# GpSimd's sums over keys by head, and VectorE's row maxima ahead of the rotation's additions

## The chip, the cores and the metric

One Trainium2 chip, 8 cores. Each core runs the same program on the same tokens, and only the last part is divided: each core then takes its own tile of 128 positions of every batch. The metric is the device time in microseconds (us) of the slowest core, the median of the runs; less is better. The engines of a core are TensorE (PE, its weight loads PEld), VectorE (DVE), ScalarE (ACT), GpSimd (POOL) and SyncE (SP), whose queue issues all DMAs here. Each engine works through its own list in order and waits at semaphores.

## The reference, cut to what matters

The first of four layers sets the time that is spoken of here: causal attention over 4 batches of 1024 tokens, 128 wide, with 16 heads of 64 and rotary embedding. Behind it come a gated feed-forward layer, a second attention and a layer with a mixture of experts.

```python
q, k, v = (einsum('btd,od->bto', x, w) for w in (wq, wk, wv))   # then split into 16 heads of 64
q, k = apply_rotary_emb(q, cos, sin), apply_rotary_emb(k, cos, sin)
scores = einsum('bhid,bhjd->bhij', q, k) * 64 ** -0.5
probs = softmax(where(causal, scores, -inf), axis=-1)
out = einsum('bhij,bhjd->bhid', probs, v)
x = x + layernorm(einsum('btd,od->bto', out, wo))
```

## The kernel before

The attention runs over 32 pairs of heads (4 batches of 8 pairs), `g` from 0 to 31, in a software pipeline. While pair `g` is attended, `g + 1` and `g + 2` get their row maxima, and `g + 2` and `g + 3` their projections and rotation. A pair has 8 tiles `kt` of 128 keys. A core holds all scores of one tile for two heads transposed, keys on partitions and up to 1024 queries in a row, in two chunks `c` of 512.

TensorE's list, in `pair(g)`, sets the order of a pair: for each tile the scores of the next tile (L536), one or two "visits", and the product with the values (`weigh`, L560). A visit (`max_visit`, L495 to L503) computes a part of the scores once more, queries on partitions, so that VectorE can take row maxima; nine visits (VISITS, 0 to 8) make a pair, 5 to 8 of pair `g + 1` beside tiles 0 to 3 and 0 to 4 of pair `g + 2` beside tiles 4 to 6. Most use both banks of `ms`, visits 0, 1 and 3 a bank of scores, `st`. Between them, also in `ms`, stand the projections of queries and keys (`project`, L474; `j` = 0, 1 for the queries' chunks at the end of a pair, 2 and 3 for the keys' behind tiles 0 and 1), the sums over keys (`sum_keys`, L574), values, and the transpose of the maxima. `take` makes each use of a bank wait until its last reader has let it go.

VectorE's list is written out by hand. `turn(g, (step, j), ...)` is the rotation of chunk `j`: step 0 multiplies the projection in `ms` by cosines and sines into `extra` and frees the bank, step 1 shuffles partitions, step 2 adds the two products into `qs` or `ks` and raises `rope_done`. `visits(g, n)` takes the maxima of visit `n` (L1439) into `mxs`. All `tensor_tensor` of VectorE stand on one line of the profile, that of the helper `tt` (L1334). Behind visit 8 the maxima of both chunks are joined (128x8). Besides come the low parts of the queries, the reciprocals of the sums (L1451), and `scale_out`, which multiplies the output of the last pair by them (128x1024).

GpSimd sums the exponentials over the keys: `add_keys(g, kt)` adds tile `kt`, both heads at once, to `psum_keys` (L1206 for tile 1, behind a copy, L1205; L1212 for the others). It also computes the differences and low parts of the keys (L1189, L1190, L1196) and the inverse roots of the layer norms (L1183).

ScalarE takes the exponentials (L996) and, between them, copies (L943): the high part of the rotated keys behind the exponentials of tile 3, when all four additions have raised `rope_done`. SP loads the weights of pair `g + 3` at the same signal, ahead of the stores of the inverses.

VectorE's loop over the pairs, where the change lies:

```python
turn(g + 2, (1, 0), (2, 0))
...
visits(g + 1, 5)
turn(g + 2, (1, 1), (2, 1), (0, 2), (1, 2), (2, 2))
visits(g + 1, 6)
turn(g + 2, (0, 3), (1, 3), (2, 3))
visits(g + 1, 7)
...
visits(g + 1, 8)
visits(g + 2, 0)
```

Of the kernel before, what the change touches and what calls it, by code (L numbers as in the profile page):

```python
# [23 lines left out]
ALU = mybir.AluOpType  # L24
AX = mybir.AxisListType

P = 128
B, T, D = 4, 1024, 128
TILES = T // P
# [52 lines left out]
SPARE = 3  # L82
# [42 lines left out]
def unit(kt, c):  # L125

    return UNITS.index((kt, c))
# [12 lines left out]
def block_program(nc, x_in, early, masks, late, rope, wl0, wffn, wmoe, out):  # L140
    with ExitStack() as ctx:
        def sb(name, shape, dt=F32):
            return ctx.enter_context(nc.sbuf_tensor(name, shape, dt))

        def sem(name):
            return ctx.enter_context(nc.semaphore(name))
# [14 lines left out]
        mv = sb("mv", [P, TILES, 2])  # L161
        var = sb("var", [P, TILES])
        rstd = sb("rstd", [P, TILES])
        mxs = sb("mxs", [P, 2, 2, 2 * TILES])
        mx = mxs[:, 0]
        mrows = sb("mrows", [2 * TILES, P], F32R)
        rows = sb("rows", [P, P])
# [30 lines left out]
        def cut(a, n):  # L198
            return area[:, a:a + n]
# [5 lines left out]
        p0 = [p_area[:, 0], p_area[:, 1], p_more[:, 0]]  # L205
        psum_keys = cut(8192, 2 * T).rearrange("p (h t) -> p h t", h=2)
# [14 lines left out]
        at, col = {}, 0  # L221
# [59 lines left out]
        dve_own, pool_own, apart_sem = sem("dve_own"), sem("pool_own"), sem("apart")  # L281
# [4 lines left out]
        full_dve, full_act = sem("full_dve"), sem("full_act")  # L286
# [3 lines left out]
        mx_ready, rows_ready, xT_ready, values_ready = sem("mx_ready"), sem("rows_ready"), sem("xT_ready"), sem("values_ready")  # L290
        st_full, max_full = ([sem(name + str(h)) for h in range(2)] for name in ("st_full", "max_full"))
        exps, weighed, added = sem("exps"), sem("weighed"), sem("added")
# [126 lines left out]
        def _(pe):  # L419
# [88 lines left out]
            def maxima(g):  # L508
                to = take(0, by=(rows_ready, g + 1))
                pe.wait_ge(mx_ready, g + 1)  # L510
                nc.tensor.transpose(to[0:2 * TILES, 0:P], mxs[:, g % 2, 0, :], at["ident"]).then_inc(full_act, 1)

            def scores(g, kt, c):

# [52 lines left out]

            def sum_keys(g):

                pe.wait_ge(added, (TILES - 1) * (g + 1))  # L570
                to = take(1, by=(sums_ready, g + 1))
                for k in range(4):
                    h, c = divmod(k, 2)
                    mm = nc.tensor.matmul(to[32 * k:32 * k + 32, :], ones[:], psum_keys[:, h, c * CH:(c + 1) * CH],  # L574
                                          start=True, stop=True, skip_group_check=True)
                mm.then_inc(full_act, 1)
# [364 lines left out]
        def _(act):  # L941
# [42 lines left out]
            def exponentials(g, kt, c):  # L984

                a, z = max(c * CH, kt * P), (c + 1) * CH
                for h in range(2):
                    act.wait_ge(st_full[h], PER_PAIR * g + unit(kt, c) + 1)
                gone, tile = divmod(TILES * g + kt - SPARE, TILES)
                if gone >= 0:  # L990
                    if tile == TILES - 1:
                        act.wait_ge(av_full, 2 * (gone + 1))
                    else:
                        act.wait_ge(weighed, (TILES - 1) * gone + tile + 1)
                    act.wait_ge(added, (TILES - 1) * gone + max(tile, 1))
                nc.scalar.activation(p0[(TILES * g + kt) % SPARE][:, :, a:z], st_pair[c][:, :, a - c * CH:CH], ACT.Exp,  # L996
                                     scale=SCALE0).then_inc(exps, 1)

# [38 lines left out]
            done = Tally(ms_act)  # L1037
# [139 lines left out]
        def _(pool):  # L1177
            own, var_done = Tally(pool_own), Tally(var_ready)
# [16 lines left out]
                pool.wait_ge(dhi_done, g + 1)  # L1195
                nc.gpsimd.tensor_tensor(DL[g % 2], dk, DH[g % 2].bitcast(F32), ALU.subtract).then_inc(klo_done, 1)  # L1196

            def add_keys(g, kt):

                pool.wait_ge(exps, PER_PAIR * g + unit(kt, 0 if kt < 4 else 1) + 1)  # L1200
                this, before = (p0[(TILES * g + k) % SPARE] for k in (kt, kt - 1))
                if kt == 1:
                    if g > 0:
                        pool.wait_ge(sums_ready, g)
                    nc.gpsimd.tensor_copy(psum_keys[:, :, 0:P], before[:, :, 0:P]).then_inc(pool_own, own.up())  # L1205
                    done = nc.gpsimd.tensor_tensor(psum_keys[:, :, P:T], before[:, :, P:T], this[:, :, P:T], ALU.add)  # L1206
                else:
                    pool.wait_ge(added, (TILES - 1) * g + kt - 1)
                    if kt == TILES - 1:
                        pool.wait_ge(pool_own, own.seen())  # L1210
                    cols = slice(kt * P, T)
                    done = nc.gpsimd.tensor_tensor(psum_keys[:, :, cols], psum_keys[:, :, cols], this[:, :, cols],  # L1212
                                                   ALU.add)
                done.then_inc(added, 1)

            nc.gpsimd.memset(neghalf[:], -0.5).then_inc(pool_own, own.up())
# [18 lines left out]
            for g in range(ALL):  # L1235
                for kt in range(1, TILES):
                    if kt == 2 and (g > PAIRS and g % PAIRS in (2, 3) or g % PAIRS == PAIRS - 4 and batch_of(g) + 1 < B):

                        inverse_roots()
                    if kt == 6 and g + 2 < ALL:  # L1240
                        key_differences(g + 2)
                    add_keys(g, kt)
                if g + 2 < ALL:
                    key_low_parts(g + 2)

# [81 lines left out]
        def _(dve):  # L1327
            own, full = Tally(dve_own), Tally(full_dve)
# [4 lines left out]
            def tt(dst, a, b, op):  # L1333
                return nc.vector.tensor_tensor(dst, a, b, op)  # L1334
# [90 lines left out]
            def visits(g, *numbers):  # L1425

                if g >= ALL:
                    return
                columns = mxs[:, g % 2].rearrange("p c (h i) -> p c h i", h=2)
                for n in numbers:  # L1430
                    source = (st_pair[0] if n in ON_SCORES else ms_pair) if g > 0 else first_pairs[n % len(first_pairs)]
                    if n == 0 and g > 1:
                        dve.wait_ge(rows_ready, g - 1)
                    for h in range(2):
                        dve.wait_ge(max_full[h], len(VISITS) * g + n + 1)
                    off = 0
                    for i, c, width in VISITS[n]:
                        k = i % 4 if c else i
                        last = nc.vector.tensor_reduce(columns[:, c, :, k], source[:, :, off:off + width], AX.X, ALU.max)  # L1439
                        off += width  # L1440
                    last.then_inc(max_free if g > 0 else first_free, 1)
                if numbers[-1] == len(VISITS) - 1:
                    dve.wait_ge(*((max_free, len(VISITS) * g) if g > 0 else (first_free, len(VISITS))))
                    both = [columns[:, c, :, a:a + 4] for c, a in ((0, 4), (1, 0))]
                    tt(both[0], both[0], both[1], ALU.max).then_inc(mx_ready, 1)

            def invert_sums(g):
                dve.wait_ge(sums_loaded, 4 * DMAS * (g + 1))
# [46 lines left out]
            for g in range(ALL):  # L1495
                half_out = g > PAIRS and g % PAIRS in (2, 3)
                next_tokens = g % PAIRS == PAIRS - 4 and batch_of(g) + 1 < B
                turn(g + 2, (1, 0), (2, 0))
                if half_out:
                    attention_out(g % PAIRS - 2)  # L1500
                if next_tokens:
                    moments(TILES, lambda i: x_all[:, (batch_of(g) + 1) * TILES + i, :])
                visits(g + 1, 5)
                turn(g + 2, (1, 1), (2, 1), (0, 2), (1, 2), (2, 2))
                visits(g + 1, 6)
                turn(g + 2, (0, 3), (1, 3), (2, 3))
                visits(g + 1, 7)
                if g > 0:
                    invert_sums(g - 1)
                visits(g + 1, 8)  # L1510
                visits(g + 2, 0)
                if g + 2 < ALL:
                    query_low_parts(g + 2)
                visits(g + 2, 1, 2, 3, 4)
                if g > 0:
                    scale_out(g - 1)
                turn(g + 3, (0, 0), (0, 1))
                if half_out:
                    add_attention(batch_of(g) - 1, g % PAIRS - 2)
                if next_tokens:  # L1520
                    batch_tokens(batch_of(g) + 1, known=True)
# [114 lines left out]
            both = at["bias1"].rearrange("p (n k) -> p n k", k=2)  # L1636
# [80 lines left out]
            for half in range(2):  # L1717
                dve.wait_ge(ms_dve, read.next())
                last = tt(qkv[:, 2 * half:2 * half + 2, :], ms[:].rearrange("p (r c) -> p r c", r=2)[:, :, 0:3 * D],
                          at["bin"].unsqueeze(1).broadcast_to([P, 2, 3 * D]), ALU.add)  # L1720
# [4 lines left out]
            for s in range(B):  # L1725
                last = tt(prod[:, s], qkv[:, s, 0:D].unsqueeze(1).broadcast_to([P, B, D]), qkv[:, :, D:2 * D], ALU.mult)
# [43 lines left out]
            for e in range(EXPERTS):  # L1770
                dve.wait_ge(y_full, e + 1)
                for s in range(B):
                    a = acc[:, s * D:(s + 1) * D]
# [97 lines left out]
```

## Time and profile before

| | us |
|---|---|
| median of 3 runs | 1689.42 (1689.31 to 1689.72) |
| the profiled execution | 1688.93 |
| its span, slowest core (core 1) | 1687.1 |
| spans of the cores | 1671.3 to 1687.1 |
| busy PE, DVE, ACT, POOL | 1404.9, 1259.9, 668.4, 839.9 |

The span runs from the first to the last instruction of a core. Busy time is the sum of an engine's instructions, and an instruction that stands at a port counts as busy. In a row of the timeline the bracket at the end is the idle time ahead of the instruction and what ended it. The chain of waits is followed back from the last instruction; its "issue" is time in which an engine waited for nothing that the profile shows.

### The profile page before, as it was taken

How to read it: one execution, taken by the hardware profiler on the slowest of the kernel's cores; microseconds unless marked ns; L12 is line 12 of the kernel's file. 1: busy time of each engine (PE TensorE's matmuls, PEld its weight loads, DVE VectorE, ACT ScalarE, POOL GpSimd, SP SyncE). 2: the span in 40 equal slices, each digit the busy share in tenths (PEclk: the TensorE clock that was granted, in tenths of full speed). 3: DMA queues.
4: the chain of work that ended last, by engine and by line, in shares of the span. 5: the costliest groups of instructions: out<-in, count | busy, mean ns of one | idle time of the engine just before them, and what ended most of it. 6: DMA issues, size and time to landing. Idle time of an engine off the chain costs nothing.

```text
span 1687.1 us, 27359 instructions; the slowest of 8 cores (1671.3 to 1687.1 us)
## 1 busy us (share of the span) xinstructions
PE 1404.9 (83%) x10568; PEld 804.2 (48%) x10568; DVE 1259.9 (75%) x1954; ACT 668.4 (40%) x918; POOL 839.9 (50%) x461
## 2 busy tenths in 40 slices
PE   3689988899888898989889898899878677999286
PEld 2345544454554444555444455554455434555155
DVE  4778988888778788977888897888457776554523
ACT  1144444444334443433344443344411136666032
POOL 2266655666556656655665765575813443330000
PEclk8699999999999999999999999999989878999688
DMA  3000100001000000100000010010104000000000
GB/s 104 4 6 29 27 19 19 19 24 32 19 19 19 19 19 19 35 19 18 21 19 19 19 26 22 12 33 16 41 14 140 1 0 1 1 2 1 0 1 7
DMA packets 19969, 36.35 MB, mean 22 GB/s; under 512 B 3904, under 2 KB 13824, under 8 KB 19456
## 3 DMA queue, kind: packets, MB, share of 16 engines
q1 hardware_dynamic: 19840, 34.59, 7.3%
q8 instruction: 85, 1.39, 0.4%
q14 instruction: 44, 0.36, 0.1%
HBM read 33.50 MB, written 0.52 MB: 20 GB/s over the span
## 4 chain that ended last, share of the span: by engine, by line
PE 40%; DVE 40%; issue 13%; POOL 3%; ACT 2%; DMA 1%; DVEq 0%; SPq 0%; POOLq 0%; ACTq 0%
DVE mxs L1439 14%; PE av L560 6%; DVE extra L1334 6%; PE st L536 6%; PE ms L474 6%; DVE area L1334 5%; DVE ops L1334 3%; PE ms L587 3%; PE ms L495 3%; DVE area L1359 2%; DVE extra L1402 2%; PE ms L574 2%; PE ms L777 2%; PE st L886 2%; DVE stats L1345 2%
## 5 line engine op out<-in xcount | busy, mean ns | idle before, releaser
L996 ACT ACTIVATE area<-st 128x1024 f32<-128x1024 f32 (+3 forms) x256 | 201.0, 812 | 328.9 <-PE st L536 227.8
L1212 POOL TENSOR_TENSOR area<-area 128x1280 f32<-128x1280 f32 (+2 forms) x128 | 274.4, 2144 | 57.5 <-ACT area L996 50.1
L536 PE MATMUL st<-ops 64*128 64x512 f32 (+3 forms) x2304 | 291.4, 373 | 1.6 <-ACT p_more L996 1.2
L1439 DVE TENSOR_REDUCE mxs<-ms 128x2 f32<-128x1024 f32 (+3 forms) x283 | 236.5, 863 | 48.9 <-PE ms L503 43.1
L536 PEld LDWEIGHTS st<-ops 64*128 64x128 f32 x2304 | 203.8, 197 | 144.9 <-issue 109.8
L1334 DVE TENSOR_TENSOR extra<-ms,area 128x1024 f32<-128x1024 f32 x128 | 153.5, 1219 | 100.7 <-PE ms L474 100.6
L560 PE MATMUL av<-area 128*64 128x512 f32 (+3 forms) x1024 | 205.7, 509 | 1.8 <-ACT area L996 1.8
L474 PE MATMUL ms<-xT,w 128*128 128x512 f32 x256 | 150.9, 697 | 64.0 <-DVE mxs L1439 61.6
L1183 POOL TENSOR_TENSOR rstd<-var,neghalf 128x8 f32<-128x8 f32 (+3 forms) x34 | 51.1, 1503 | 256.4 <-DVE var L1351 256.2
L996 ACT ACTIVATE p_more<-st 128x1024 f32<-128x1024 f32 (+2 forms) x128 | 100.3, 811 | 166.8 <-PE st L536 114.4
L1212 POOL TENSOR_TENSOR area<-area,p_more 128x1536 f32<-128x1536 f32 (+2 forms) x64 | 137.3, 2145 | 34.2 <-ACT p_more L996 30.9
L495 PE MATMUL ms<-ops 64*128 64x512 f32 (+1 forms) x566 | 116.8, 424 | 39.8 <-DVE extra L1334 17.5
L1334 DVE TENSOR_TENSOR area<-extra 128x512 f32<-128x512 f32 x128 | 143.0, 1120 | 9.2
L943 ACT ACTIVATE area<-ms 128x512 f32<-128x512 f32 (+1 forms) x100 | 59.5, 596 | 170.2 <-PE ms L574 121.9
L1439 DVE TENSOR_REDUCE mxs<-st 128x2 f32<-128x1024 f32 (+2 forms) x101 | 120.5, 1197 | 2.1 <-PE st L503 1.2
L943 ACT ACTIVATE ops<-area 128x1024 fp32r<-128x1024 f32 x96 | 101.2, 1055 | 39.4 <-DVE area L1334 34.4
L1205 POOL COPY area<-area 128x256 f32<-128x256 f32 x21 | 8.3, 397 | 212.1 <-ACT area L943 200.0
L474 PEld LDWEIGHTS ms<-xT,w 128*128 128x128 f32 x256 | 44.1, 203 | 144.7 <-DVE mxs L1439 86.5
L1633 DVE TENSOR_REDUCE mxs<-ms 128x1 f32<-128x512 f32 x128 | 85.5, 689 | 34.6 <-PE ms L777 33.9
L1334 DVE TENSOR_TENSOR area<-area 128x1024 f32<-128x1024 f32 (+3 forms) x53 | 99.4, 1884 | 9.5 <-DMA area<-inverse 9.0
L560 PE MATMUL av<-p_more,area 128*64 128x512 f32 (+3 forms) x512 | 101.4, 503 | 0.0
L1402 DVE STREAM_SHUFFLE extra<-extra 128x512 f32<-128x512 f32 x128 | 93.5, 733 | 0.0
(179 smaller groups left out, 2461.9 us busy)
## 6 DMA issues: line engine op xcount, KB each, us to landing
area<-inverse SPq DMA_DIRECT2D x64, 256.0 KB, 4.0
area<-wmoe SPq DMA_DIRECT2D x8, 514.0 KB, 12.9
w<-wl SPq DMA_DIRECT2D x32, 128.0 KB, 2.1
w<-wl SPq DMA_DIRECT2D x32, 64.0 KB, 1.9
rows<-area SPq DMA_DIRECT2D x128, 2.0 KB
area<-late SPq DMA_DIRECT2D x1, 1622.5 KB, 8.9
x_all<-x_in SPq DMA_DIRECT2D x1, 1536.0 KB, 14.2
area<-rope SPq DMA_DIRECT2D x1, 1024.0 KB, 11.0
```

The lines of the kernel that those rows point to most:

```text
L474: nc.tensor.matmul(take(j % 2), w0[:, kind, :], xT[:, batch_of(g) % 2, c * CH:(c + 1) * CH], start=True, stop=True).then_inc(full_dve, 1)
L495: last[h] = nc.tensor.matmul(to[:, h, off:off + width], QH[u][r, i * P:(i + 1) * P], KH[g % 2][r, c * CH:c * CH + width], start=True, stop ...
L536: last[h] = nc.tensor.matmul(st_pair[c][:, h, a - c * CH:CH], k[r], q[r, a:z], start=(kt == 0 and n == 0), stop=(n == len(products) - 1), ...
L560: mm = nc.tensor.matmul(av[h * C0:(h + 1) * C0, a:z], v0[:, g % 2, kt, h * C0:(h + 1) * C0], p0[(TILES * g + kt) % SPARE][:, h, a:z], star ...
L943: return nc.scalar.activation(dst, src, ACT.Copy)
L996: nc.scalar.activation(p0[(TILES * g + kt) % SPARE][:, :, a:z], st_pair[c][:, :, a - c * CH:CH], ACT.Exp, scale=SCALE0).then_inc(exps, 1)
L1183: nc.gpsimd.tensor_tensor(rstd[:, 0:n], var[:, 0:n], neghalf[:].broadcast_to([P, n]), ALU.pow).then_inc(rstd_ready, 1)
L1212: done = nc.gpsimd.tensor_tensor(psum_keys[:, :, cols], psum_keys[:, :, cols], this[:, :, cols], ALU.add)
L1334: return nc.vector.tensor_tensor(dst, a, b, op)
L1402: nc.vector.stream_shuffle(turned[:, j % 2, 1], turned[:, j % 2, 1], SWAP).then_inc(dve_own, own.up())
L1439: last = nc.vector.tensor_reduce(columns[:, c, :, k], source[:, :, off:off + width], AX.X, ALU.max)
L1633: nc.vector.tensor_reduce(mx[:, c, column:column + 1], source, AX.X, ALU.max).then_inc(m_free, 1)
```

## The change

Three things. VectorE's list: the additions of the keys' rotation, (2, 2) and (2, 3), move behind the maxima of visit 6 and of visit 7, which stood behind them. GpSimd: each sum over keys becomes two, one for each head, the copy of tile 1 too, and a half waits for the same head's half of the tile before. VectorE's maxima: tiles with one chunk go straight to a third plane of `mxs`, and the joining of the two chunks is a reduction over the planes instead of a `tensor_tensor`. The counts of the semaphore `added` double.

```diff
-        mxs = sb("mxs", [P, 2, 2, 2 * TILES])
+        mxs = sb("mxs", [P, 2, 3, 2 * TILES])
...
-                nc.tensor.transpose(to[0:2 * TILES, 0:P], mxs[:, g % 2, 0, :], at["ident"]).then_inc(full_act, 1)
+                nc.tensor.transpose(to[0:2 * TILES, 0:P], mxs[:, g % 2, 2, :], at["ident"]).then_inc(full_act, 1)
...
-                pe.wait_ge(added, (TILES - 1) * (g + 1))
+                pe.wait_ge(added, 2 * (TILES - 1) * (g + 1))
...
-                    act.wait_ge(added, (TILES - 1) * gone + max(tile, 1))
+                    act.wait_ge(added, 2 * ((TILES - 1) * gone + max(tile, 1)))
...
-            def add_keys(g, kt):
+            def add_keys(g, kt, h):
...
-                this, before = (p0[(TILES * g + k) % SPARE] for k in (kt, kt - 1))
+                this, before = (p0[(TILES * g + k) % SPARE][:, h] for k in (kt, kt - 1))
+                total = psum_keys[:, h]
...
-                    nc.gpsimd.tensor_copy(psum_keys[:, :, 0:P], before[:, :, 0:P]).then_inc(pool_own, own.up())
-                    done = nc.gpsimd.tensor_tensor(psum_keys[:, :, P:T], before[:, :, P:T], this[:, :, P:T], ALU.add)
+                    nc.gpsimd.tensor_copy(total[:, 0:P], before[:, 0:P]).then_inc(pool_own, own.up())
+                    done = nc.gpsimd.tensor_tensor(total[:, P:T], before[:, P:T], this[:, P:T], ALU.add)
                 else:
-                    pool.wait_ge(added, (TILES - 1) * g + kt - 1)
+                    pool.wait_ge(added, 2 * (TILES - 1) * g + 2 * (kt - 2) + h + 1)
...
-                    done = nc.gpsimd.tensor_tensor(psum_keys[:, :, cols], psum_keys[:, :, cols], this[:, :, cols],
-                                                   ALU.add)
+                    done = nc.gpsimd.tensor_tensor(total[:, cols], total[:, cols], this[:, cols], ALU.add)
...
-                    add_keys(g, kt)
+                    for h in range(2):
+                        add_keys(g, kt, h)
...
-                        k = i % 4 if c else i
-                        last = nc.vector.tensor_reduce(columns[:, c, :, k], source[:, :, off:off + width], AX.X, ALU.max)
+                        last = nc.vector.tensor_reduce(columns[:, c if i >= 4 else 2, :, i], source[:, :, off:off + width], AX.X, ALU.max)
...
-                    both = [columns[:, c, :, a:a + 4] for c, a in ((0, 4), (1, 0))]
-                    tt(both[0], both[0], both[1], ALU.max).then_inc(mx_ready, 1)
+                    joined = mxs[:, g % 2].rearrange("p c (h i) -> p h i c", h=2)
+                    nc.vector.tensor_reduce(columns[:, 2, :, 4:8], joined[:, :, 4:8, 0:2], AX.X, ALU.max).then_inc(mx_ready, 1)
...
-                turn(g + 2, (1, 1), (2, 1), (0, 2), (1, 2), (2, 2))
+                turn(g + 2, (1, 1), (2, 1), (0, 2), (1, 2))
                 visits(g + 1, 6)
-                turn(g + 2, (0, 3), (1, 3), (2, 3))
+                turn(g + 2, (2, 2), (0, 3), (1, 3))
                 visits(g + 1, 7)
+                turn(g + 2, (2, 3))
```

## Rows read from the trace of the kernel before

**Rows 1.** The page, the chain that ended last, share of the span by engine.
```profile
PE 40%; DVE 40%; issue 13%; POOL 3%; ACT 2%; DMA 1%; DVEq 0%; SPq 0%; POOLq 0%; ACTq 0%
```

**Rows 2.** TensorE's waits, 50 to 1205 us: total, times, longest.
```profile
PE ms L474 <- DVE mxs L1439: 61.6, 30, 2.2
...
PE ms L495 <- DVE extra L1334: 17.5, 24, 2.4
...
PE ms L587 <- DVE extra L1334: 6.3, 6, 1.2
```

**Rows 3.** The chain of waits, 628 to 671 us: start, us, what.
```profile
631.66 2.20 issue
...
635.20 1.26 PE ms L474 x2
...
669.86 1.79 PE ms L474 x2
```

**Rows 4.** Timeline of one pair, 624 to 660 us: start, us, instruction.
```profile
629.01 0.40 POOL L1205 COPY area<-area 128x256 f32<-128x256 f32 x1 [7.93 <-ACT area L943]
...
629.37 4.01 POOL L1206 TENSOR_TENSOR area<-area 128x1792 f32<-128x1792 f32 x1
...
631.32 1.73 PE L560 MATMUL av<-area 128*64 128x384 f32 x8
631.46 2.48 DVE L1334 TENSOR_TENSOR area<-extra 128x512 f32<-128x512 f32 x1
...
633.53 3.70 POOL L1212 TENSOR_TENSOR area<-area,p_more 128x1536 f32<-128x1536 f32 x1
...
638.52 0.56 PE L495 MATMUL ms<-ops 64*128 64x256 f32 x2
...
639.34 1.06 ACT L943 ACTIVATE ops<-area 128x1024 fp32r<-128x1024 f32 x1
...
640.21 1.29 DVE L1439 TENSOR_REDUCE mxs<-ms 128x2 f32<-128x512 f32 x2 [0.99 <-PE ms L503]
...
641.98 0.42 PE L495 MATMUL ms<-ops 64*128 64x384 f32 x2
...
642.28 1.02 ACT L996 ACTIVATE area<-st 128x1024 f32<-128x1024 f32 x1 [1.88 <-PE st L544]
...
644.21 1.57 DVE L1334 TENSOR_TENSOR mxs<-mxs 128x8 f32<-128x8 f32 x1
644.23 0.69 PE L536 MATMUL st<-ops 64*128 64x384 f32 x6
...
653.39 2.37 POOL L1196 TENSOR_TENSOR ops<-area,ops 128x1024 fp32r<-128x1024 f32 x1
653.42 3.42 DVE L1334 TENSOR_TENSOR area<-area 128x1024 f32<-128x1024 f32 x1
```

**Rows 5.** Timeline of another pair, 441 to 448 us.
```profile
441.58 4.01 POOL L1206 TENSOR_TENSOR area<-p_more,area 128x1792 f32<-128x1792 f32 x1
...
443.67 2.49 DVE L1334 TENSOR_TENSOR area<-extra 128x512 f32<-128x512 f32 x1
...
445.55 2.10 POOL L1183 TENSOR_TENSOR rstd<-var,neghalf 128x8 f32<-128x8 f32 x1
```

**Rows 6.** Groups by line and shape, 300 to 1300 us: busy us, mean ns.
```profile
L1190 POOL TENSOR_TENSOR area<-area 128x896 f32<-128x896 f32 x24 | 50.2, 2093 | 0.0
...
L1189 POOL COPY area<-area 128x128 f32<-128x128 f32 x24 | 6.9, 289 | 27.5 <-DVE ops L1334 27.5
```

**Rows 7.** Windows: length, busy (count) by engine; behind them PEclk, DMA, GB/s.
```profile
80.00:1160.00 1080.00, 959.76 (x7595) 536.73 (x7593) 916.26 (x1118) 452.48 (x622) 665.88 (x332) 0.96 0.08 21
...
636.50:638.00 1.50, 1.50 (x10) 1.21 (x10) 1.46 (x3) 0.00 (x0) 0.73 (x1) 0.50 0.00 0
```

**Rows 8.** Timeline of GpSimd, 927 to 962 us.
```profile
927.74 4.01 POOL L1206 TENSOR_TENSOR area<-area,p_more 128x1792 f32<-128x1792 f32 x1
...
961.20 4.02 POOL L1206 TENSOR_TENSOR area<-area 128x1792 f32<-128x1792 f32 x1
```

## The prediction

> **What bounds the kernel now.** I read the chain of waits first, then TensorE's own waits over the 32 head pairs, then one pair instruction by instruction. The chain is shared evenly by TensorE and VectorE, and 13% of it is "issue" [rows 1]: an engine stands although no semaphore holds it. TensorE stops at one place above all: 30 times for up to 2.2 us, 61.6 us in sum, a projection (L474) waits for a row maximum (L1439). Smaller: 17.5 us in 24 waits of the first visit behind a pair, and 6.3 us in 6 waits of the output projection, both for VectorE's multiplication into extra [rows 2].
>
> One pair shows why. In the chain an "issue" of 2.20 us ends at 633.86, then comes the maximum of visit 6, then the projection at 635.20; the next pair has the same at 669.86, 34.66 us on [rows 3]. In the timeline this issue is VectorE's addition (2, 2): issued at 631.46, it lasts 2.48 us, because GpSimd's sum over keys (128x1792, 4.01 us) runs until 633.38; 0.56 us after that it is done [rows 4]. GpSimd's next sum, in turn, is issued at 633.53 and takes 3.70 us where its size alone gives 3.46. So an addition of VectorE with both inputs in SBUF and a GpSimd sum exclude each other, instruction by instruction. The same lock holds three more instructions of a pair: the 128x8 maximum takes 1.57 us, and scale_out takes 3.42 us, issued 0.03 us behind GpSimd's low parts, which run 653.39 to 655.76 [rows 4]. The last is what delays the next pair's multiplications, and with them the first visit.
>
> The stop costs twice. After it the granted clock is 0.50 (1.2 GHz of 2.4) for a stretch [rows 7]; over 1080 us the mean is 0.96, so about 2 x 0.04 x 1080 = 86 us pass at half clock, which costs at most 43. A pair without such a stretch takes 33.46 us (927.74 to 961.20 [rows 8]) against 34.66, so one costs 1.2 us. Not every stop has one; I take 25 of the 30, 30 us.
>
> **The change, part by part.** I keep the pair's times, 629 to 645.
>
> *Row maxima ahead of the additions.* Visit 6's last matmul is done just before weigh starts at 631.32, and VectorE is free at 631.46 [rows 4]. Its maximum, 1.29 us, now runs to 632.8. TensorE itself reaches the projection at 631.32 + 1.73 = 633.05. The wait is gone: 2.15 us, 30 times, the 61.6 us; and the half-clock stretches, which follow that stop, 30 us.
>
> *The addition (2, 2)* is issued at 632.8 instead. *GpSimd's split:* 1792 elements take 4.01 us, 896 take 2.09 [rows 4, 6], so 2.14 ns an element and 0.17 us an instruction. The sum of tile 1 becomes copy, sum, copy, sum, 2 x (0.29 + 2.09) us less 0.04 of overlap at each of three borders (629.01 + 0.40 against 629.37): from 629.01 to 633.65. The addition goes in there and ends at 634.2; the projection's result is there at about 634.2 too, so nothing is lost. In all GpSimd gets 7 more sums and one more copy a pair, about 7 x 0.17 + 0.2 = 1.4 us, hidden by the 7.93 us that it idles ahead of each pair [rows 4]; without that cover it would be 1.4 us on every pair. Its wait for its own last sum (0.15 us ahead of 633.53) goes too, as a half needs only the same head's half of the tile before.
>
> On that per-instruction cost the Trainium skill (GPSIMD Engine Reference, Performance versus the Vector engine) has a measured 4497 ns for an addition of 2048 elements; pro rata, an estimate, halves would then be free, 1.97 us for 896 elements. The row says 2.09. By the page tile 3 below ends 0.6 us earlier, and the forecast would be 1588.
>
> *The addition (2, 3)* comes behind visit 7's maximum. Visit 7 moves forward with the projection. In the trace its maximum ends at 641.50, 6.30 us after the projection began; without the half clock (1.2) and without the addition in front (0.35, half of its 0.69) that is 4.75 us, so at 637.8 VectorE issues the addition. GpSimd: tile 2, two halves of 1.81 us. A sum that waited for VectorE starts in effect 0.17 us before VectorE's end (633.53 + 3.70 - 3.46 against 633.94), so they end at 634.2 - 0.17 + 1.81 + 1.77 = 637.6, and tile 3's first half (640 elements, 1.54 us) follows directly. It beats the addition by 0.2 us; I take it so, though 0.2 us is near my error. The addition then ends at 637.57 + 1.54 + 0.55 = 639.7.
>
> Who waits for it: ScalarE's copy of the rotated keys (L943, 1.06 us at 639.34 [rows 4]) stands in its queue ahead of the exponentials of tile 4 (1.02 us). Copy to 640.8, exponentials to 641.8, so tile 5's scores can start at 641.85. TensorE reaches visit 8 3.35 us earlier, at 638.6, and these scores 2.25 us later (641.98 to 644.23), at 640.9. It stops 0.95 us, 30 times: 28.5 us given back. Bounds: had the addition won, 0; had it to let both halves pass, 0.95 + 1.50 = 2.45 us a pair.
>
> The others that follow the addition have room. The load of the next pair's weights (SP's queue, with the stores of the inverses behind it) is used only after 653; GpSimd's key differences wait also for the query's low parts, which VectorE makes behind the 128x8 maximum of 644.21; the reciprocal, now behind the addition, comes up to 2 us later in the pair, and scale_out uses it 11 us on.
>
> *The 128x8 maximum as a reduction.* It is 1.57 us at a lock, which for a single tensor input I expect to fall to a few tenths; no row shows a reduction out of SBUF beside a running sum, so between nothing and 1.57. Either way nothing on TensorE: freed of the stop above, VectorE is ahead of it here, since its next maxima wait for visits.
>
> *scale_out* then comes while GpSimd is in halves of 128 or 256 elements (0.5 to 0.7 us), ahead of the low parts: instead of 2.34 us it waits at most 0.7. The multiplications follow the projection, and the first visit follows TensorE's own scores. Of the 17.5 us I take 16, of the 6.3 us 3.5. Bound: nothing of it, if the low parts still get in first.
>
> Sum: 61.6 + 30 + 16 + 3.5 - 28.5 = 82.6. Against the profiled execution's 1688.93 (span 1687.1, median of the runs 1689.42) that gives **1606**.
>
> **Rivals.**
>
> *The addition (2, 3) gets in first.* Nothing is given back: 1688.9 - 111 = 1578. For it: my margin is 0.2 us of some 9 us summed up. Against: the sum comes out on GpSimd's side.
>
> *The clock still falls.* TensorE still stops 0.95 us a pair; if that is enough for half-clock stretches, the 30 us stay: 1636. Against: these stops are less than half as long as the present one. The same time would come from scale_out gaining nothing and tile 3 holding a bit longer.
>
> *Slower: GpSimd doesn't let VectorE in between back-to-back halves.* Now a wait for its own last sum separates them; afterwards nothing does. If the addition (2, 2) had to stand until tile 3 is through, at 640.3 (633.65 and four halves, 3.6 and 3.05 us), the multiplication and visit 7 would come at 642.2 instead of 638.52, 3.7 us late; with 0.8 regained at the first visit about 2.8 us a pair, 1773. It decides from two halves let past (3.6 us) on, where gain and loss cancel. Against it is a row: at 445.55 GpSimd's rstd is issued directly behind the 1792 sum (441.58 + 4.01) with VectorE's addition waiting since 443.67, and the addition ends at 446.16, 0.57 us after the sum, while rstd is stretched [rows 5]. First come is served. The Trainium skill (SBUF — State Buffer, Who interferes with whom) says the same, that the order of issue decides who blocks, and also that the lock lasts for a whole instruction.
>
> *No effect.* If TensorE met another late result at the same place, a pair would stay at 34.66 us and the time at 1689. Nothing in the timeline stands there: I give it little.
>
> **How the numbers follow.** Forecast (1590 to 1620) 0.45; the addition first (1570 to 1590) 0.2; clock or scale_out unchanged (1620 to 1660) 0.2; no effect 0.05 (0.03 of it within 0.2%, the rest to both sides); slower 0.1. The range leaves out the last two and the upper end of the third, and a little of the second's lower one: 1572 to 1648. It comes from the bounds 0 to 2.45 us of tile 3 and 0 to 30 us of the clock. A measurement tells 0.2%, 3.4 us, from no change: faster 0.86, same 0.03, slower 0.11.
>
> **What would show it.** Right: L474 no longer among TensorE's waits; addition (2, 2) behind visit 6's maximum, shorter than 1.5 us; the mean clock over the pairs near 1.00; pairs of about 31.5 us; ScalarE's key copy behind an addition (2, 3) of 1.5 to 2 us, and a new stop of about 1 us of tile 5's scores for an exponential. Wrong: that stop missing (1578) or a multiplication that waits behind an addition of over 3 us (slower); 0.50 still in the clock's row.

## The result, and the profile after

The changed kernel takes 1606.09 us (median of 4 runs) against 1689.37 for the one before: ratio 0.950, 95% interval 0.948 to 0.952. One of the four executions took 1737.97 us at a lower granted clock, and the ratios leave such executions out. Timed again with the last experiments it was 1608.2, ratio 0.952 (0.950 to 0.953). The forecast was 1606. Its parts did not come out as well as its sum, and most of what follows is about that.

TensorE's waits over the pairs, 50 to 1125 us (total, times, longest), answer to [rows 2]:

```profile
PE ms L574 <- DVE mxs L1439: 18.4, 7, 3.8
PE st L495 <- ACT ops L943: 11.1, 8, 6.7
...
PE ms L495 <- DVE extra L1335: 6.6, 28, 0.9
...
PE ms L587 <- DVE extra L1335: 3.0, 6, 0.6
PE st L536 <- ACT area L996: 2.5, 7, 0.4
...
PE ms L474 <- DVE mxs L1439: 1.5, 1, 1.5
PE st L536 <- ACT p_more L996: 1.2, 3, 0.4
```

The projection's stop is gone, 61.6 us to 1.5. What TensorE waits for now is what the first row says: the sums over keys wait up to 3.8 us for a row maximum, in 7 pairs. That row was in the kernel before too, to the same tenth, but no part of the change touches it. Of the second row the kernel before had the longest wait alone:

```profile
PE ms L574 <- DVE mxs L1439: 18.4, 7, 3.8
PE st L495 <- ACT ops L943: 7.1, 1, 7.1
```

The timeline of one ordinary pair, 584 to 616 us, against [rows 4] (VectorE's L1334 is L1335 now, GpSimd's L1206 and L1212 are L1207 and L1213):

```profile
584.19 0.29 POOL L1206 COPY area<-area 128x128 f32<-128x128 f32 x1 [5.19 <-ACT area L943]
...
584.44 2.12 POOL L1207 TENSOR_TENSOR area<-area 128x896 f32<-128x896 f32 x1
...
586.70 1.29 DVE L1439 TENSOR_REDUCE mxs<-ms 128x2 f32<-128x768 f32 x2 [0.20 <-PE ms L503]
586.74 2.09 POOL L1207 TENSOR_TENSOR area<-area 128x896 f32<-128x896 f32 x1
587.91 1.47 DVE L1335 TENSOR_TENSOR area<-extra 128x512 f32<-128x512 f32 x1
588.15 1.13 PE L474 MATMUL ms<-xT,w 128*128 128x512 f32 x2
588.78 4.07 POOL L1213 TENSOR_TENSOR area<-area,p_more 128x768 f32<-128x768 f32 x2
...
591.59 1.29 DVE L1439 TENSOR_REDUCE mxs<-ms 128x2 f32<-128x512 f32 x2 [0.27 <-PE ms L503]
592.79 0.68 DVE L1335 TENSOR_TENSOR area<-extra 128x512 f32<-128x512 f32 x1
592.81 7.04 POOL L1213 TENSOR_TENSOR area<-area 128x640 f32<-128x640 f32 x4
...
593.51 1.06 ACT L943 ACTIVATE ops<-area 128x1024 fp32r<-128x1024 f32 x1 [1.93 <-DVE area L1335]
...
594.48 1.01 ACT L996 ACTIVATE area<-st 128x1024 f32<-128x1024 f32 x1
...
595.94 0.17 DVE L1445 TENSOR_REDUCE mxs<-mxs 128x8 f32<-128x16 f32 x1
595.97 0.69 PE L536 MATMUL st<-ops 64*128 64x384 f32 x6
...
605.16 1.37 DVE L1335 TENSOR_TENSOR area<-area 128x1024 f32<-128x1024 f32 x1
...
607.21 2.38 POOL L1196 TENSOR_TENSOR ops<-area,ops 128x1024 fp32r<-128x1024 f32 x1
```

To be seen here: visit 6's maximum runs as soon as its visit is done (586.70), and the projection starts at 588.15 without a bracket, so without a wait. The addition (2, 2) waits from 587.91 for the end of the second half of tile 1 (588.83) and gets in, although tile 2's first half is already issued at 588.78; that half is held up instead. The addition (2, 3) is issued at 592.79 and tile 3's sums at 592.81: it is first by 0.02 us and takes 0.68. ScalarE waits 1.93 us for it, but tile 5's scores (595.97) have no bracket either. The joined maxima take 0.17 us, and scale_out 1.37 us, 2 us ahead of GpSimd's low parts.

```profile
614.78 0.29 POOL L1206 COPY area<-p_more 128x128 f32<-128x128 f32 x1 [5.18 <-ACT area L943]
```

The next pair's copy comes 30.59 us after this one's, where a pair had taken 34.66, or 33.46 without a half-clock stretch. The brackets, 5.19 and 5.18 us against 7.93, are GpSimd's idle time ahead of a pair. The granted clock, against [rows 7], same columns:

```profile
80.00:1160.00 1080.00, 1013.98 (x8125) 562.42 (x8122) 836.75 (x1172) 489.18 (x672) 809.72 (x611) 0.98 0.09 23
```

In slices of 2 us between 80 and 1100 us I count 21 stretches at half clock before and 7 after. Of the 21, 18 follow the projection's stop, two the sums' stops and one a first visit. Of the 7, six follow the sums' stops of 2.2 to 3.8 us, and one a stop of 1.66 us for the key copy with one of 0.42 us behind it.

### The profile page after: what moved, and what is told of

Same layout as the page of the kernel before. It is cut to its first block and busy times, and to the rows that moved or that the text cites. A ratio compares the mean times of both kernels' runs of the same rounds, so it can differ in the third digit from the quotient of the medians.

```text
span 1605.1 us, 27838 instructions; the slowest of 8 cores (1591.7 to 1605.1 us)
## 1 busy us (share of the span) xinstructions
PE 1391.6 (87%) x10568; PEld 795.4 (50%) x10568; DVE 1140.8 (71%) x1954; ACT 669.1 (42%) x918; POOL 933.4 (58%) x717
## 5 line engine op out<-in xcount | busy, mean ns | idle before, releaser
L1213 POOL TENSOR_TENSOR area<-area 128x640 f32<-128x640 f32 (+5 forms) x256 | 335.6, 1337 | 7.9 <-ACT area L996 7.9
L536 PE MATMUL st<-ops 64*128 64x512 f32 (+3 forms) x2304 | 280.5, 362 | 5.3 <-ACT p_more L996 2.6
L536 PEld LDWEIGHTS st<-ops 64*128 64x128 f32 x2304 | 193.6, 188 | 144.9 <-issue 105.9
L1335 DVE TENSOR_TENSOR extra<-ms,area 128x1024 f32<-128x1024 f32 x128 | 153.6, 1220 | 88.2 <-PE ms L474 88.2
L1213 POOL TENSOR_TENSOR area<-area,p_more 128x768 f32<-128x768 f32 (+3 forms) x128 | 171.8, 1363 | 5.7 <-ACT p_more L996 5.6
L474 PE MATMUL ms<-xT,w 128*128 128x512 f32 x256 | 147.6, 685 | 3.7 <-ACT xT L943 1.7
L495 PE MATMUL ms<-ops 64*128 64x512 f32 (+1 forms) x566 | 112.1, 409 | 30.2 <-DVE y L1465 7.6
L1335 DVE TENSOR_TENSOR area<-extra 128x512 f32<-128x512 f32 x128 | 129.8, 1017 | 4.2
L1634 DVE TENSOR_REDUCE mxs<-ms 128x1 f32<-128x512 f32 x128 | 85.4, 688 | 34.7 <-PE ms L777 34.5
L1206 POOL COPY area<-area 128x128 f32<-128x128 f32 x42 | 12.7, 303 | 166.0 <-ACT area L943 154.2
L1287 POOL TENSOR_TENSOR parts<-parts,area 128x512 fp32r<-128x512 f32 x32 | 41.1, 1289 | 86.4 <-ACT area L1072 86.0
```

What stands on the lines that cost most here:

```text
L474: nc.tensor.matmul(take(j % 2), w0[:, kind, :], xT[:, batch_of(g) % 2, c * CH:(c + 1) * CH], start=True, stop=True).then_inc(full_dve, 1)
L495: last[h] = nc.tensor.matmul(to[:, h, off:off + width], QH[u][r, i * P:(i + 1) * P], KH[g % 2][r, c * CH:c * CH + width], start=True, stop ...
L536: last[h] = nc.tensor.matmul(st_pair[c][:, h, a - c * CH:CH], k[r], q[r, a:z], start=(kt == 0 and n == 0), stop=(n == len(products) - 1), ...
L1213: done = nc.gpsimd.tensor_tensor(total[:, cols], total[:, cols], this[:, cols], ALU.add)
L1634: nc.vector.tensor_reduce(mx[:, c, column:column + 1], source, AX.X, ALU.max).then_inc(m_free, 1)
```

## The experiments

All ran beside the kernel before. Pair times are taken from one copy of GpSimd's key differences (L1189) to the next, in ordinary pairs, those without output projection or new tokens.

**Only the order.** GpSimd's sums stay whole, the maxima stay a `tensor_tensor`.

```diff
-                turn(g + 2, (1, 1), (2, 1), (0, 2), (1, 2), (2, 2))
+                turn(g + 2, (1, 1), (2, 1), (0, 2), (1, 2))
                 visits(g + 1, 6)
-                turn(g + 2, (0, 3), (1, 3), (2, 3))
+                turn(g + 2, (2, 2), (0, 3), (1, 3))
                 visits(g + 1, 7)
+                turn(g + 2, (2, 3))
```

> Only the two additions move; GpSimd's sums stay whole, the 128x8 maximum stays a tensor_tensor. Theory (the port decides, and the order alone moves the wait): TensorE's stop at the projection goes, but the addition (2, 3) now meets the whole sum of tile 3 (128x1280, 2.9 us), the key copy of ScalarE comes 3 us later, and tile 5's scores stop about 2 us a pair; scale_out keeps its lock. 1660 to 1690, so little or nothing. Rival (the projection's stop is what is to be had, so the order is the whole change): 1600 to 1630.

Measured: 1677.78 us, ratio 0.9925 (0.990 to 0.995). A pair of it in the timeline:

```profile
630.14 2.92 POOL L1212 TENSOR_TENSOR area<-area 128x1280 f32<-128x1280 f32 x1
630.34 3.26 DVE L1334 TENSOR_TENSOR area<-extra 128x512 f32<-128x512 f32 x1
...
633.64 1.06 ACT L943 ACTIVATE ops<-area 128x1024 fp32r<-128x1024 f32 x1 [4.51 <-DVE area L1334]
634.60 1.01 ACT L996 ACTIVATE area<-st 128x1024 f32<-128x1024 f32 x1
...
634.75 0.50 PE L495 MATMUL st<-ops 64*128 64x512 f32 x2 [1.50 <-ACT ops L943]
...
635.66 0.80 PE L536 MATMUL st<-ops 64*128 64x384 f32 x6 [0.41 <-ACT area L996]
```

The time lies in the range of the theory, and the pair shows its steps. GpSimd has the port 0.2 us earlier, the addition (2, 3) lasts 3.26 us, the key copy starts when it ends, and TensorE stops 1.50 us for the copy and 0.41 us for the exponentials behind it: 1.9 us where 2 were expected. The granted clock falls behind these stops as it did behind the old one: there are 19 stretches, 14 of them here. A stretch also costs more: in a pair with one TensorE is busy for 31.9 us, against 31.4 in the kernel before and 30.0 without a stretch. So TensorE's waits fall by 32 us in sum and the time by 12 only. Most ordinary pairs take 34.4 to 34.5 us.

**Only the split.** The order and the maxima of the kernel before, with

```diff
-                    add_keys(g, kt)
+                    for h in range(2):
+                        add_keys(g, kt, h)
```

and what belongs to it.

> Only GpSimd's sums are halved; VectorE's order and the 128x8 maximum as before. Theory (the wait for the port is what costs; halves let the addition in within 0.3 us even where it stood): the projection's stop shrinks from 2.15 to about 0.5 us, the half-clock stretches mostly go, a further 0.4 us is lost at visit 8; 1625 to 1640. Rival (the order is what counts, the split only serves the addition (2, 3)): 1670 to 1690.

Measured: 1638.04 us, ratio 0.969 (0.967 to 0.972); a pair takes 32.26 us. Its TensorE waits, 50 to 1130 us:

```profile
PE ms L474 <- DVE mxs L1440: 15.9, 31, 1.5
PE ms L495 <- DVE mxs L1440: 14.4, 54, 0.4
```

The projection's stop is 0.5 us a pair, with the addition still in front of the maximum; in ordinary pairs some 0.4 us more are lost at the next visits; 4 half-clock stretches are left. The halves alone do not get scale_out in ahead of GpSimd's low parts. In 20 of 29 pairs it is still issued 0.06 us behind them and keeps its lock:

```profile
620.34 2.39 POOL L1196 TENSOR_TENSOR ops<-area,ops 128x1024 fp32r<-128x1024 f32 x1
...
620.40 3.41 DVE L1335 TENSOR_TENSOR area<-area 128x1024 f32<-128x1024 f32 x1
```

So the split alone is worth 52 us and the order alone 12, and together they are worth 83: the order needs the split, as without it the wait only moves to the next addition, and only with both does scale_out come first in nearly all pairs (28 of 29).

**Only the reduction.**

```diff
-                    tt(both[0], both[0], both[1], ALU.max).then_inc(mx_ready, 1)
+                    nc.vector.tensor_reduce(columns[:, 2, :, 4:8], joined[:, :, 4:8, 0:2], AX.X, ALU.max).then_inc(mx_ready, 1)
```

> Only the joining of the maxima becomes a reduction. My prediction gave it nothing on TensorE once the stop is gone. In the kernel before, VectorE is late from there to the next pair, so here it could let scale_out in ahead of GpSimd's low parts: the first visit's wait (17.5 us in sum) goes, 1668 to 1675. Rival (a reduction out of SBUF takes the same lock, or the 1.4 us only make scale_out wait longer): 1687 to 1691.

Measured: 1687.67 us, ratio 0.999 (0.998 to 1.001): no change, and my theory for it falls. The timeline says why:

```profile
641.80 0.17 DVE L1444 TENSOR_REDUCE mxs<-mxs 128x8 f32<-128x16 f32 x1
...
643.30 1.22 DVE L1334 TENSOR_TENSOR ops<-area,ops 128x1024 fp32r<-128x1024 f32 x1
...
646.13 0.29 POOL L1189 COPY area<-area 128x128 f32<-128x128 f32 x1
646.38 2.10 POOL L1190 TENSOR_TENSOR area<-area 128x896 f32<-128x896 f32 x1
646.48 1.23 DVE L1438 TENSOR_REDUCE mxs<-st 128x2 f32<-128x1024 f32 x1 [1.97 <-PE st L503]
...
650.54 2.38 POOL L1196 TENSOR_TENSOR ops<-area,ops 128x1024 fp32r<-128x1024 f32 x1
651.02 2.99 DVE L1334 TENSOR_TENSOR area<-area 128x1024 f32<-128x1024 f32 x1
```

The reduction saves its 1.4 us, and the query's low parts (643.30) come earlier. But VectorE then stands 1.97 us for TensorE's visit 1 (646.48), so scale_out (651.02) comes 9.22 us behind the joined maxima, where [rows 4] have 9.21 (644.21 to 653.42). GpSimd does gain: its key differences, which waited 27.5 us in 24 pairs for the query's low parts [rows 6], start here without a bracket (646.13), and its own low parts come 8.74 us behind the joined maxima instead of 9.18. So scale_out still comes second, in each of 29 pairs, here by 0.48 us where [rows 4] have 0.03. It is held for less long (2.99 us against 3.42), and the first visit's wait falls from 17.5 to 12.1 us in sum, but the time does not show it.

**The change without the reduction** (order and split alone).

> The changed kernel with the 128x8 maximum as a tensor_tensor again. Theory (VectorE is ahead of TensorE at this place, up to 1.9 us idle behind the query's low parts, so the lock costs nothing on TensorE; and halves let it in within 1.3 us): 1603 to 1609. Rival (the maximum's wait hands the port to GpSimd and moves the query's low parts behind another half, so that the visits behind it wait): 1615 to 1635.

Measured: 1605.81 us, ratio 0.950 (0.948 to 0.952), the changed kernel beside it 1608.2. VectorE in one pair:

```profile
595.73 0.49 DVE L1335 TENSOR_TENSOR mxs<-mxs 128x8 f32<-128x8 f32 x1
...
597.28 1.23 DVE L1335 TENSOR_TENSOR ops<-area,ops 128x1024 fp32r<-128x1024 f32 x1
600.40 1.23 DVE L1440 TENSOR_REDUCE mxs<-st 128x2 f32<-128x1024 f32 x1 [1.90 <-PE st L503]
```

Between halves the joined maxima take 0.49 us in place of 1.57, and 1.90 us of idle time behind the low parts take it up. The third part of the change is worth nothing, before or after.

**The reciprocal first.** The changed kernel, with the reciprocal ahead of the addition (2, 3), which is so issued 1 us later.

```diff
-                turn(g + 2, (2, 3))
                 if g > 0:
                     invert_sums(g - 1)
+                turn(g + 2, (2, 3))
```

> The changed kernel, with VectorE's reciprocal (0.94 us) ahead of the addition (2, 3) instead of behind it: the addition is issued 1 us later and loses the port to the first half of tile 3. Theory (my step on tile 3, which in the changed kernel went the other way by 0.02 us): addition of 1.1 us or more, key copy 1.4 us later, tile 5's scores stop about 1 us in each of 30 pairs, 1630 to 1640. Rival (the key copy has slack): 1603 to 1610.

Measured: 1623.72 us, ratio 0.961 (0.959 to 0.963).

```profile
601.79 3.49 POOL L1213 TENSOR_TENSOR area<-area 128x640 f32<-128x640 f32 x2
...
602.85 1.03 DVE L1335 TENSOR_TENSOR area<-extra 128x512 f32<-128x512 f32 x1
...
603.92 1.06 ACT L943 ACTIVATE ops<-area 128x1024 fp32r<-128x1024 f32 x1 [3.37 <-DVE area L1335]
...
605.03 0.50 PE L495 MATMUL st<-ops 64*128 64x512 f32 x2 [0.36 <-ACT ops L943]
...
605.94 0.44 PE L536 MATMUL st<-ops 64*128 64x384 f32 x2 [0.41 <-ACT area L996]
```

GpSimd is first, the addition (602.85) ends 0.5 us behind tile 3's first half (1.54 us from 601.79), the key copy is late, and TensorE stops in two places. An ordinary pair takes 31.70 us against 30.59: 1.1 us, of which these two stops are 0.77; the prediction had 0.95 and this expectation 1. The whole kernel loses 16 to 18 us and stays below the 1630 expected: the addition loses a race that it had won in 17 ordinary pairs alone. In 9 others the inverse roots stand among GpSimd's sums, and the changed kernel already stops there for the key copy or for the exponentials behind it.

**The same idea once more.** In the three pairs that prepare the next batch, the moments leave their place ahead of visit 5's maximum, and GpSimd's inverse roots, there and in the six pairs with an output projection, move behind later sums.

```diff
-                if next_tokens:
-                    moments(TILES, lambda i: x_all[:, (batch_of(g) + 1) * TILES + i, :])
                 visits(g + 1, 5)
...
                     query_low_parts(g + 2)
+                if next_tokens:
+                    stats_done = statistics(TILES, lambda i: x_all[:, (batch_of(g) + 1) * TILES + i, :])
                 visits(g + 2, 1, 2, 3, 4)
+                if next_tokens:
+                    variances(TILES, stats_done)
...
-                    if kt == 2 and (g > PAIRS and g % PAIRS in (2, 3) or g % PAIRS == PAIRS - 4 and batch_of(g) + 1 < B):
+                    if kt == 4 and g > PAIRS and g % PAIRS in (2, 3):
                         inverse_roots()
...
+                if g % PAIRS == PAIRS - 4 and batch_of(g) + 1 < B:
+                    inverse_roots()
                 if g + 2 < ALL:
                     key_low_parts(g + 2)
```

> The changed kernel, and the same idea once more: in the 3 pairs that prepare the next batch, the moments (3.9 us of VectorE) no longer stand ahead of visit 5's maximum, but behind the query's low parts and visit 4; GpSimd's roots move with them, and in the 6 pairs with an output projection the roots move from ahead of tile 2's sums to ahead of tile 4's. Theory (what is left of the waits: the sums over keys wait 3.8 us for visit 5's maximum in those pairs, and 0.6 us are lost to the key copy in the other six): 11 + 4 us, and some 4 us of half clock behind the long stops: 1587 to 1597. Rival (the moments only delay the later maxima, and the stop moves there): 1602 to 1610.

Measured: 1586.46 us, ratio 0.938 (0.936 to 0.940), against 0.952 (0.950 to 0.953) for the changed kernel beside it; that is just below the 1587 to 1597 expected. TensorE's waits, 50 to 1120 us:

```profile
PE ms L574 <- DVE mxs L1448: 14.8, 6, 3.1
...
PE st L495 <- ACT ops L943: 6.8, 1, 6.8
```

The pairs that prepare a batch took 35.9 to 38.1 us up to their key differences and take 30.6 to 31.1. The key copy's wait falls from 8 times to the first one alone, which the kernel before had too, and 3 half-clock stretches are left. The sums' stop did in part move. In the pairs that prepare a batch it was 3.1, 3.8 and 3.8 us, and is nothing in the first and 1.8 in the others, which follow an output projection; but in the pairs behind these, where the normalised tokens are still written ahead of the first maximum, it grows from 2.2 to 3.1 us. So that row gives 3.6 us where the theory had 11. The rest comes mostly from the key copy and its exponentials (some 6 us of waits) and from the clock. The two moves were not run apart.

The changed kernel once more:

> The changed kernel as it is, for comparison in the same call: 1603 to 1608 (ratio 0.948 to 0.952) by every theory.

It gave 1608.2 us, ratio 0.952.

## Why the prediction was right, and where it was not

The first part of its mechanism was right, the race behind it was not, and the sum agrees by luck: errors of some 20 us on either side cancel. Measured terms are differences of TensorE's waits, except the clock, an estimate: 14 stretches fewer at the 1.2 us of [rows 3, 8].

| term, us | forecast | measured |
|---|---|---|
| the projection's stop | 61.6 | 60.1 |
| half clock | 30 | 17 |
| first visit | 16 | 10.9 |
| output projection | 3.5 | 3.3 |
| given back at tile 5's scores | -28.5 | -7.7 |
| sum | 82.6 | 83.6 |

The whole moved by 83.3 us.

- *Maxima ahead of the additions:* right. The wait of [rows 2] went, from 30 times to once.
- *The halves and their cost:* right. 896 elements take 2.09 to 2.12 us, as [rows 6] had it, so a split is not free, only hidden. The estimate from the Trainium skill (GPSIMD Engine Reference, Performance versus the Vector engine), 1.97 us, was not borne out.
- *The addition (2, 2):* right, 1.47 us in an ordinary pair, between two halves, with nothing behind it late.
- *The addition (2, 3):* the step that failed. "It beats the addition by 0.2 us" came out the other way: in all 17 ordinary pairs the addition is first, by 0.02 to 0.04 us. From the copy of tile 1 (584.19) to the addition's issue pass 8.60 us where the forecast has 8.79 (629.01 to 637.8), and to tile 3's sums 8.62 where it has 8.56; so most of the error lies in VectorE's way to the addition. An ordinary pair takes 30.6 us and not 31.5, and the new stop of 1 us that was to show the mechanism is missing there. What its loss would cost was about right (1.1 us a pair with the reciprocal first, against 0.95). What is given back, 7.7 us, comes from 9 other pairs, in which the inverse roots shift GpSimd's list; the prediction worked out one kind of pair and took it 30 times.
- *The clock:* mis-sized. I took a stretch away for 25 stops, but only 18 of the 21 stretches followed this stop, and 14 fewer were counted. Six of the seven that are left are in pairs where TensorE stops 2.2 to 3.8 us for a maximum that stands behind VectorE's work on tokens; that wait stood in the same list as [rows 2], and I did not weigh it.
- *scale_out:* right in the timeline (1.37 us, ahead of the low parts), but not by the halves alone, as the split alone shows. The first visit keeps about 0.2 us a pair, where I had left 0.05.
- *The reduction:* nothing, as forecast; the order and the split alone give the same time. That a reduction out of SBUF runs in 0.17 us beside a GpSimd sum was open and is now shown (595.94, during tile 3's second half).

Of the rivals, "the addition gets in first" is what happened in the ordinary pairs. Its 1578 failed by the clock (13 us), the 7.7 us of the other pairs, the first visit (5 us) and the projection (1.5 us). "The clock still falls" was right in part: seven stretches stay, but none in an ordinary pair. Whether a stop of 0.95 us in every pair would bring one was not tried. With the order alone TensorE stopped 0.96 and 0.97 us for the key copy in two pairs, and in the changed kernel 1.2 to 1.6 us behind each output projection, and no stretch followed. "GpSimd doesn't let VectorE in" is refuted by 588.78 and 588.83: the half that stood behind was issued already and had to wait.

## What to carry to other kernels

Where two engines exclude each other at a port, a long instruction of the one off the path is a wait for the other that no semaphore shows: look for a short operation with a long duration, and split the long instruction or move the short one behind the work that somebody waits for; here the two together gave more than the sum of each alone. Count what stands behind the moved operation in every queue (here ScalarE's copy and, behind it, exponentials), and work the balance out for each kind of iteration, not for the ordinary one alone. Time that an engine saves ahead of a wait for a third one is lost in that wait (here 1.97 us for a visit), so it does not bring the engine to the port any earlier.

## What the runs showed of the hardware

Whoever has issued first gets the port at the next instruction boundary, even if the holder's next instruction is already issued (the addition waits from 587.91, GpSimd's next half is issued at 588.78, the running one ends at 588.83, and the addition gets in). A few hundredths of a microsecond decide, and stably: in 34 ordinary pairs, of two profiles of the changed kernel, the addition (2, 3) is issued 0.01 to 0.05 us ahead of tile 3's sums and takes 0.68 us every time. scale_out, issued 0.03 us behind the low parts, takes 3.42 us [rows 4].

The granted clock fell to half behind 18 of the 25 projection's stops of 2.15 us between 80 and 1100 us in the kernel before. With the order alone it fell behind 14 of 15 pairs of stops of 1.50 and 0.41 us close together. With the reciprocal first, stops of 0.36 and 0.41 us in the ordinary pairs were followed by no stretch; its 6 stretches all follow the sums' stops of 2.2 to 3.8 us, which the changed kernel has too.
